# Moving token placement, expert choice and two TensorE products within the pairs of an attention and expert kernel

### What does this kernel compute?

```python
x = x + attention(layernorm(x))      # q, k, v; 50*tanh(qk/8/50); causal softmax; output projection
t = layernorm(x)
shared = gelu(t @ sw1 + sb1) @ sw2 + sb2
probs = softmax(t @ gate_w + gate_b)
topk_p, topk_i = top_k(probs, 2)
combine[token, topk_i] = topk_p
h = gelu(einsum('td,edf->etf', t, w1) + b1)
y = einsum('etf,efd->etd', h, w2) + b2
x = x + shared + einsum('te,etd->td', combine, y)
```

### Which lines change?

On VectorE the places of the tokens (place_tokens, pair 0) and the choice of experts (choose, now pair 6 instead of 7) stand ahead of the emptying of the keys and queries. On ScalarE the exponential of the gate moves ahead by three instructions. On TensorE, in pair 4, the output projection stands behind the queries and keys of the next pair; in pair 5 the hidden product stands behind the values product.

```diff
@@ ScalarE
                     clamp(i, p, 2)
                     exponentiate(i, p, 2)
+                    if i >= 1 and p == 6:
+                        exp_gate(i - 1)
                     clamp(i, p, 0)
                     clamp(i, p, 1)
                     exponentiate(i, p, 0)
-                    if i >= 1 and p == 6:
-                        exp_gate(i - 1)
@@ VectorE
                     if chunk is not None:
                         weigh_values(*chunk)
+                    if p == 0 and i >= 2:
+                        place_tokens(i - 2)
                     if p == 1 and i >= 1:
                         split_values(*chunk)
                     if p == 3 and i >= 1:
                         add_attention(i - 1)
                     if p == 6 and i >= 1:
                         split_hidden(i - 1)
+                        choose(i - 1)
                     if p + 1 < PAIRS:
                         empty_qk(i, p + 1)
...
                     if p == 7 and i >= 1:
-                        choose(i - 1)
                         add_shared(i - 1)
                     if chunk is not None and p != 1:
                         split_values(*chunk)
-                    if i >= 2 and p == 0:
-                        place_tokens(i - 2)
@@ TensorE
-            MIDDLE = {4: (turn2,), 5: (gate, hidden), 7: (shared_out,)}
-            LATE = {5: turn_logits, 7: count_earlier}
+            MIDDLE = {4: turn2, 5: gate, 7: shared_out}
+            LATE = {5: (hidden, turn_logits), 7: (count_earlier,)}
...
-                    if p >= 4:
+                    if p > 4:
                         project_out(i, p - 4)
-                    elif i >= 1 and p != 2:
+                    elif i >= 1 and p in (0, 1, 3):
                         project_out(i - 1, p + 4)
                     if p + 1 < PAIRS:
                         project_qk(i, p + 1)
                     elif i + 1 < NSEQ:
                         project_qk(i + 1, 0)
+                    if p == 4:
+                        project_out(i, 0)
```

More of the change, by code:

```diff
@@ L1343, in _ @@
                         project_qk(i + 1, 0)
+                    if p == 4:
+                        project_out(i, 0)
                     if i >= 1 and p in MIDDLE:
-                        for piece in MIDDLE[p]:
-                            piece(i - 1)
+                        MIDDLE[p](i - 1)
                     if i + 1 < NSEQ and p == 6:
@@ L1368, in _ @@
                     if i >= 1 and p in LATE:
-                        LATE[p](i - 1)
+                        for piece in LATE[p]:
+                            piece(i - 1)
             i = NSEQ - 1
```

### Where does the old version spend its time?

One profiled execution on the slowest core, in us unless ns is written; L12 is line 12 of the kernel. 1 busy time (PEld: TensorE's weight loads), 2 busy tenths in 40 slices (PEclk: granted clock), 3 DMA queues, 4 the chain that ended last, 5 costly groups with the idle time before them and its releaser, 6 DMA issues.

```text
span 2242.0 us, 39929 instructions
## 1 busy us (share of the span) xinstructions
PE 1976.0 (88%) x14653; PEld 1542.8 (69%) x14653; DVE 1557.3 (69%) x2803; ACT 1420.5 (63%) x2170; POOL 1021.2 (46%) x1195
## 2 busy tenths in 40 slices
PE   6799898989898988898989899898998975699898
PEld 4577666666666666666667667666666653699898
DVE  4578686767777776767677776777677686566565
ACT  6678576757676757676766766676666652344444
POOL 3445354544454444454535353445354551544344
PEclk9999999999999999999999999999999987799999
DMA  3000000100000000000101010101010102765564
GB/s 122 1 10 20 20 29 20 30 20 20 29 20 29 20 29 20 15 34 12 37 10 39 10 39 10 38 10 39 10 39 1 39 25 98 217 190 172 158 186 142
DMA packets 73665, 112.51 MB, mean 50 GB/s; under 512 B 9715, under 2 KB 52218, under 8 KB 73476
## 3 DMA queue, kind: packets, MB, share of 16 engines
q1 hardware_dynamic: 58468, 67.86, 10.7%
q0 software_dynamic: 15008, 42.10, 5.0%
HBM read 63.10 MB, written 48.65 MB: 50 GB/s over the span
## 4 chain that ended last, share of the span: by engine, by line
PE 53%; DVE 34%; ACT 9%; issue 3%; DMA 1%; POOL 0%; DVEq 0%; SPq 0%; POOLq 0%
PE bank_o L1238 8%; DVE norm L796 6%; PE ring L1196 6%; PE ring L1217 4%; DVE q_lo L785 4%; DVE kT L780 4%; PE ring L1144 3%; PE ring L1222 3%; PE ring L1150 3%; PE ring L1145 3%; PE ring L1203 3%; ACT prob L591 3%; ACT prob L585 2%; DVE oTl L810 2%; DVE oTh L808 2%
## 5 line engine op out<-in xcount | busy, mean ns | idle before, releaser
L508 POOL TENSOR_SCALAR_AFFINE_SELECT prob<-prob 128x256 f32<-128x256 f32 x512 | 221.3, 454 | 692.4 <-ACT prob L591 692.3
L585 ACT ACTIVATE prob<-ring 128x1024 f32<-128x1024 f32 (+1 forms) x384 | 328.2, 877 | 257.6 <-PE ring L1222 254.0
L780 DVE TENSOR_TENSOR kT<-ring,kT 64x512 fp32r<-64x512 f32 x256 | 176.3, 689 | 319.7 <-ACT kT L598 315.2
L1238 PE MATMUL bank_o<-prob,v 128*32 128x512 f32 (+3 forms) x4096 | 328.2, 464 | 77.0 <-DVE weighed L801 66.3
L520 POOL TENSOR_TENSOR key_sum<-prob 128x768 f32<-128x768 f32 x128 | 245.5, 1918 | 248.2 <-PE bank_d L1252 236.5
L591 ACT ACTIVATE prob<-prob 128x1024 f32<-128x1024 f32 (+1 forms) x384 | 344.0, 914 | 5.2
L1238 PEld LDWEIGHTS bank_o<-prob,v 128*32 128x32 f32 x4096 | 122.6, 115 | 253.9 <-issue 168.2
L1217 PE MATMUL ring<-qT,kT 128*128 128x256 f32 (+3 forms) x1024 | 245.2, 342 | 52.3 <-DVE row L933 11.8
L1217 PEld LDWEIGHTS ring<-qT,kT 128*128 128x128 f32 x1024 | 171.2, 194 | 131.4 <-issue 67.7
L796 DVE RECIPROCAL norm<-bank_d 128x512 f32<-128x512 f32 x64 | 214.9, 3357 | 46.1 <-PE bank_d L1252 44.3
L1222 PE MATMUL ring<-q_lo,kT 128*128 128x256 f32 (+3 forms) x1024 | 231.9, 328 | 0.0
(11 more groups left out here) (224 smaller groups left out, 4742.4 us busy)
## 6 DMA issues: line engine op xcount, KB each, us to landing
xin<-first SPq DMA_DIRECT2D x71, 257.0 KB, 3.1
xin<-second SPq DMA_DIRECT2D x71, 129.0 KB, 2.4
xin<-base SPq DMA_DIRECT2D x71, 128.0 KB, 2.4
x_next<-in_x SPq DMA_DIRECT2D x16, 512.0 KB, 4.8
x_res<-in_x SPq DMA_DIRECT2D x16, 512.0 KB, 4.3
raw_e<-in_w SPq DMA_DIRECT2D x4, 1024.0 KB, 6.7
first<-pad SPq DMA_DIRECT2D x9, 257.0 KB, 4.7
second<-pad SPq DMA_DIRECT2D x9, 129.0 KB, 7.4
```

The costliest lines, as they stand in the source:

```text
L508: last = nc.gpsimd.affine_select(out=diag, in_=diag, compare_op=ALU.is_ge, fill=0.0, base=0, pattern=[[0, 2], [1, P]], channel_multiplier=-1)
L585: nc.scalar.activation(probs[p % PROBS][u][:, :, :], slot[:, :, 0:UNIT_COLS[u]], ACT.Tanh, scale=SCALE / SOFTCLAMP).then_inc(act_emptied, 1)
L780: last = nc.vector.tensor_tensor(kT[head_rows[1 - h], h, :], slot[r, 1, :], kT[r, h, :].bitcast(F32), ALU.subtract)
L1238: last = pe.matmul(bank_o[h * QD:(h + 1) * QD, j * P:N], v[:, j, f:f + QD], probs[(2 * quad + h // 2) % PROBS][u][:, h % 2, at:at + N - j ...
```

### How long did it take before?

| What | Value |
|---|---|
| Time, median of 3 runs (lowest to highest) | 2253.5 us (2251.34 to 2255.41) |
| The profiled execution: its time, its span | 2243.76 us, 2242.0 us |
| TensorE busy in the span | 1976.0 us, 88% |
| VectorE busy | 1557.3 us, 69% |
| ScalarE busy | 1420.5 us, 63% |
| GpSimd busy | 1021.2 us, 46% |
| Chain that ended last: TensorE, VectorE, ScalarE | 53%, 34%, 9% |
| Choice of experts on VectorE, one sequence: from 1031.16 to the add at 1034.79 us | 3.6 us |
| Places of the tokens on VectorE, one sequence: from 1047.71 to the reciprocal at 1053.64 us | 5.9 us |
| 32 matmuls of the values product: in pairs 5 to 7, and in pair 1 after the wait | 2.36 us, 3.28 us |
| Gelu of the shared part on ScalarE, and the table load behind it | 1.26 us, 1.28 us |

### What did the forecast say?

TensorE was taken to set the pace, about 114 us per sequence, standing still for late VectorE results. Savings of 65 + 30 - 8 = 87 us, trimmed to about 85, gave 2168 us, range 2145 to 2200.

### Did it help?

Run time went down by 6.7%.

| | Before | After |
|---|---|---|
| Median of 4 runs, us (lowest to highest) | 2253.5 (2251.34 to 2255.41) | 2103.3 (2100.48 to 2105.26) |
| Ratio, 95% interval | | 0.9333 (0.9317 to 0.9349) |
| Span of the profiled execution, us | 2242.0 | 2101.1 |
| TensorE busy, us | 1976.0 | 1931.1 |
| TensorE not busy (span less busy), us | 266.0 | 170.0 |

The change saves 150 us, more than was forecast. The table parts the 140.9 us between the two spans: TensorE stands still for 96.0 us less, and the same matmuls keep it busy for 44.9 us less. The other 9 us lie between the profiled execution of the kernel before (2243.76 us) and the median of its timed ones (2253.5 us); no trace shows where they went.

The account below looks back on a forecast made before the run.

Parts of the forecast that it names:

- The places of the tokens: VectorE, during its wait for the key copy: TensorE's wait for weighed goes, 3.75 + 0.9 us, 14 times, 65 us saved.
- The choice of experts: VectorE, 3.6 us of work in a 4.04 us gap: TensorE's waits for chosen, row and totals_of go, 30 us counted.
- clock term: TensorE's matmuls after the wait for weighed: 3.28 us returns to the usual 2.36, counted as 0.9 us, 14 times.
- TensorE's order: TensorE, pairs 4 and 5: output projection gains nothing; hidden product fills its wait but exposes the Gelu, nothing or 8 us lost.
- the sum: Whole kernel: 65 + 30 - 8 = 87 us saved, with TensorE's order entered as the loss of 8 us.
- The 8 us of loss for the order: TensorE, pair 5: the Gelu and its table load lose their cover behind the values, 0.5 us each time, 8 us.

### Why was the prediction right in direction and too small?

**The main cause.** The kernel takes 150 us less (2253.5 to 2103.3 us) because TensorE no longer stands still for VectorE results that came late in its fixed order. TensorE's idle time fell from 266.0 to 170.0 us, 96.0 us, and its busy time for the same matmuls fell from 1976.0 to 1931.1 us, 44.9 us, as the granted clock rose from 0.955 to 0.978 on average. Of that busy time, 146.0 us lay in stretches at 1.2 GHz before and 53.9 us after. The same 32 matmuls take 4.49 us at 1.2 GHz and 2.36 us at the full clock, so an estimate of what the clock gave back is half of the difference, 46 us. The moves on VectorE and ScalarE carry most of the gain: with them and TensorE's order as before, the kernel took 0.9405 of the time, and the full change 0.9333.

**The places of the tokens: right.** The prediction counted 65 us, by moving them out of the way of the reciprocal into VectorE's wait for the keys. Moved alone they gave 69 us, and TensorE's wait for the weighed values fell from 66.3 to 13.9 us. In the profiles idle time fell by 50.2 us and busy time by 10.8 us, where the prediction had 52 and 13. One assumption in it was off and did no harm: they were taken to fill their gap to 0.1 us, but took 2.6 instead of 5.9 us there, and left 3.31 us free. GpSimd's sums do not run at that time, and the first step of the places, 324 ns in the median and up to 1766 ns before, took 174 ns and at most 349 ns with only the places moved.

**The choice of experts: mechanism right, the term too small.** Counted were the waits for the flags, the shared output's slot and the counts, 30 us. Those waits did go, but with only the choice and the gate's exponential moved the kernel took 48 us less: 34.7 us less idle and 11.9 us less busy time. The prediction had no clock term for this part.

**TensorE's order: the sign was wrong in company of the rest.** The prediction counted nothing for the output projection in pair 4 and nothing to a loss of 8 us for the hidden product in pair 5, because the Gelu loses its cover. It took the wait that the hidden product fills as 1.3 us; in the kernel before it was 1.3 us in six sequences, 2.1 in eight and 6.6 in the last. With only TensorE's order changed the ratio was 1.001 (0.9992 to 1.0028), as the sum had it, and the exposed Gelu was there: 1.0 us in each of 15 sequences, 15.2 us. But the agreement is in part luck. Idle time fell by 10.6 us, 5.9 of them at the turn for the normalised rows, where the prediction had nothing (38.8 to 32.9 us), and busy time rose by 16.5 us, which it had not counted either. These two lines of TensorE's timeline in the full change show it, with the scores waiting for the Gelu and then for the clamp behind the table load:

```profile
942.04 0.50 PE L1217 MATMUL ring<-qT,kT 128*128 128x256 f32 x2 [1.01 <-ACT gelu L618]
...
944.04 0.79 PE L1217 MATMUL ring<-qT,kT 128*128 128x384 f32 x4 [0.35 <-ACT prob L585]
```

But on top of the moved places and choice, the order took the ratio from 0.9405 (0.9372 to 0.9439) to 0.9333 (0.9317 to 0.9349), 16 us by the ratios and 12 us by the medians (2115.2 to 2103.3). Idle time stayed (170.9 and 170.0 us); the gain is in busy time, 1943.0 to 1931.1 us. With only the hidden product behind the values (pair 5) on top the ratio was 0.9357, with only the output projection behind queries and keys (pair 4) 0.939, and each had 1931 to 1932 us busy. A piece costed by its waits alone looked like nothing, and went with more busy time alone (16.5 us) and with less in the other company (11.9 us).

**The step that failed: the clock was counted at one place only.** The prediction added 0.9 us, 14 times, for the matmuls that ran longer behind the wait for the weighed values: 13 us, where busy time fell by 44.9 us. That is 32 us of the miss. The 0.9 us were read from one sequence (3.28 beside 2.36 us); over the 14 sequences these matmuls took 2.36 us in five, 3.3 in three and 4.5 in six, 1.1 us more than 2.36 on average. Above all, busy time also fell where the prediction had no clock term: by 11.9 us with the choice alone, which left this wait in place (63.0 us), and by another 11.9 us when the order was put on top of places and choice. Idle time fell by 96.0 us where 52 and 30 were counted, 14 us more: places alone took 50.2 us of it, choice alone 34.7, the two together 95.1, so some 10 us came only with both; 6.6 of them are in the hidden product's wait for the low part of the queries, 32.7 us with either alone and 26.1 with both. The 8 us of loss for the order did not come. The three make 54 us, from the 87 counted to the 140.9 between the spans. The product of the three parts' ratios is 0.9675 x 0.9774 x 1.001 = 0.9466; the whole gave 0.9333, 1.3% of 2253.5 us or 30 us more than the parts by themselves; even the low ends of the three intervals multiply to 0.938, above the 0.9349 at the high end of the whole. Places and choice alone multiply to 0.9456 beside 0.9405 measured together, which is within their intervals.

**What stays open.** Waits of TensorE of the same 3.7 us were followed by a stretch at 1.2 GHz in some sequences and not in others: the matmuls behind them took 4.49 or 2.36 us. In the full change, eight transposes behind waits of 1.9 us took 1.1 us in most sequences and 1.8 to 1.9 us in three, as these two lines of TensorE's timeline show; the granted clock was 0.56 in the first and 1.00 in the second.

```profile
921.23 1.76 PE L1168 MATMUL ring<-ident,row 128*128 128x128 f32 x8 [1.89 <-DVE row L760]
...
1027.86 1.07 PE L1168 MATMUL ring<-ident,row 128*128 128x128 f32 x8 [1.89 <-DVE row L760]
```

Less idle time did not always mean less time at 1.2 GHz: with only TensorE's order changed, idle time fell by 10.6 us and the busy time at 1.2 GHz rose from 146.0 to 164.0 us. What decides it for a single wait was not tested, and why each half of the order reaches the whole gain in busy time is not explained.

### What carries over to other kernels?

When one engine sets the pace and others work in a fixed order, look for an engine's idle gap before a piece that is urgent, and put work without urgency there, ahead of the urgent piece and not behind it: here the places stood in front of the reciprocal, and their 5.9 us became a TensorE wait of 3.75. Sum the idle time and the busy time of the engine that sets the pace apart, before and after; a wait that goes can also take away slow matmuls that stand nowhere in the list of waits. Test the parts alone and together, for a part that is worth nothing alone can be worth 12 to 16 us with the rest.

### What did the runs show of the hardware?

- In the kernel before, the cost of a TensorE wait of 3.7 us was 3.7 us in one sequence and some 2 us more for the next matmuls in another, at a granted clock of 0.50 (32 matmuls in 4.50 beside 2.36 us), with the same work around it. With TensorE's order alone changed, the stretch at 0.50 lasted on into the projection that follows (1065.50 to 1071.00 us).
- TensorE's order alone took 10.6 us of idle time away and gave 16.5 us of busy time back: idle time that goes is no gain where more of the work falls into stretches at 1.2 GHz (164.0 us of busy time beside 146.0).
- Small VectorE instructions grew beside GpSimd additions: the same 128x16 addition took 165 to 178 ns in the kernel after and up to 1766 ns in the kernel before, beside a GpSimd addition of 1.85 us.
